# A graph network on one core: second hop in alternating panel order, its diagonal squares turned again from the natural load

### What is the reference?

```python
# layer 0, two hops
for k in range(2):
    agg = adj @ x
    x = tanh(concatenate([agg, x], axis=1) @ W[k])
# layer 1, the transposed product
deg = adj.sum(axis=0) + 1.0
dinv = where(deg > 0, rsqrt(deg), 0.0)
z = dinv[:, None] * (x @ W)
out = relu(dinv[:, None] * (adj.T @ z + z) + b)
# layer 2, three products with the same matrix
terms = [x, L @ x]
for _ in range(2, 4):
    terms.append(2.0 * (L @ terms[-1]) - terms[-2])
out = einsum('kni,kio->no', stack(terms), weight)
# layer 3: 8-head attention over the rows of adj, softmax over neighbours
# and after each layer:
x = layernorm(x + out)
```

### What was edited?

HOP2 runs its panels in the order 0, 7, 1, 6, 2, 5, 3, 4, and inside a row the squares that come from the scratch come first. The eight diagonal squares are no longer loaded from the scratch in HOP2: they are loaded from `adj`, turned by TensorE a second time, and the same load serves `pull_row`. So 16 squares of HOP2 come from the scratch and 20 are turned. The same diff also

- gives the turns of HOP1 four PSUM banks in place of three;
- loads each panel of `x` after one of the first squares and waits for it alone, where all eight were loaded behind the first square and waited for together;
- builds the identity on VectorE in place of GpSimd, and issues the small weight loads from GpSimd in place of ScalarE;
- lets a product that has one square only (a lone one, in PULL and BELOW) alternate the two halves of its PSUM bank, with a second addition on VectorE;
- frees the PSUM bank of a finished sum after one ScalarE copy in place of two, and adds the third product's halves on two engines side by side;
- takes the degrees inside the first row of HOP2, and shifts `pull_column` and `pull_row` among the projections.

```diff
-TURN_BANKS = 3
+TURN_BANKS, MORE_BANKS = 3, 4
...
-ROW_ORDER = {HOP1: range(PANELS), HOP2: (6, 7, 5, 4, 3, 2, 1, 0), CHEB1: range(PANELS - 1, -1, -1),
+ROW_ORDER = {HOP1: range(PANELS), HOP2: (0, 7, 1, 6, 2, 5, 3, 4), CHEB1: range(PANELS - 1, -1, -1),
              CHEB2: range(PANELS), CHEB3: (1, 7, 0, 6, 5, 2, 4, 3)}
...
     if stage == HOP1:
         return list(range(i, PANELS)) + list(range(i))
+    if stage == HOP2:
+        return sorted(range(PANELS - 1, i - 1, -1), key=lambda k: is_again(i, k))
...
+def is_again(i, k):
+
+    return k == i or not is_early(i, k)
+
+
 def is_turned(stage, i, k):
 
-    return stage == HOP1 or stage == HOP2 and not is_early(i, k)
+    return stage == HOP1 or stage == HOP2 and is_again(i, k)
 
 
 def is_kept(stage, i, k):
-    return k < i or is_early(i, k) if stage == HOP1 else True
+    return k < i or is_early(i, k) if stage == HOP1 else not is_early(i, k)
...
-PULL_AFTER = {6: 7, 7: 6, 5: 6, 4: 5, 3: 6, 2: 6, 1: 7}
+PULL_AFTER = {0: 7, 7: 7, 1: 6, 6: 7, 2: 6, 5: 7, 3: 6}
...
-    seq += column_pulls(6) + column_pulls(5) + pulls(0) + column_pulls(4) + column_pulls(3) + column_pulls(2)
-    seq += belows(6) + column_pulls(1) + belows(5) + belows(4) + column_pulls(0)
-    seq += belows(3) + belows(2) + belows(1) + belows(0)
+    seq += column_pulls(6) + column_pulls(5) + column_pulls(4) + pulls(ROW_ORDER[HOP2][-1])
+    seq += column_pulls(3) + column_pulls(2) + column_pulls(1) + belows(6) + belows(5) + belows(4)
+    seq += column_pulls(0) + belows(3) + belows(2) + belows(1) + belows(0)
...
     if stage == PULL:
-        return [(PULL if is_early(i, k) else HOP2, i, k) for k in pair(i, c)]
+        return [(HOP2 if is_again(i, k) else PULL, i, k) for k in pair(i, c)]
...
+def turn_banks():
+
+
+    of, free, last = [], [], {}
+    for square in TURN_LIST:
+        for _ in range(PB):
+            use = len(of)
+            bank = use % (MORE_BANKS if square[0] == HOP1 else TURN_BANKS)
+            of.append(bank)
+            free.append(last.get(bank, -1) + 1)
+            last[bank] = use
+    return of, free
+
+
+TURN_BANK, TURN_FREE = turn_banks()
+
...
-        x_loaded = sem("x_loaded")
+        x_loaded = [sem(f"x_loaded{i}") for i in range(PANELS)]
...
             load(LOAD_LIST[0])
-            for i in range(PANELS):
-                sp.dma_start(rows_of(x0, i), rows_of(x_rows, i)).then_inc(x_loaded, 16)
-            for square in LOAD_LIST[1:]:
+            for n, square in enumerate(LOAD_LIST[1:]):
                 load(square)
+                if n < PANELS:
+                    sp.dma_start(rows_of(x0, n), rows_of(x_rows, n)).then_inc(x_loaded[n], 16)
...
         def _(pool):
-            pool.memset(ident[:, :], 0.0).then_inc(consts_zeroed, 1)
+            for source, w, k in wb_loads:
+                for half in range(2):
+                    pool.dma_start(wb[F * half:F * half + F, w:w + k, F * half:F * half + F], source)\
+                        .then_inc(small_loaded, 16)
+            for i, source in enumerate(rows_loads):
+                pool.dma_start(per_row[:, i, :], source.partition_broadcast(P)).then_inc(small_loaded, 16)
             for i, count in enumerate((heads_read, probs_ready, probs_turned, probs_copied)):
                 pool.memset(lead[:, 2, i:i + 1], 0.0).then_inc(count, 1)
-            pool.wait_ge(consts_zeroed, 1)
-            pool.affine_select(out=ident[:, :], in_=ident[:, :], compare_op=ALU.not_equal, fill=1.0,
-                               base=0, pattern=[[-1, P]], channel_multiplier=1).then_inc(consts_ready, 1)
-            pool.wait_ge(consts_ready, 1)
...
-                    need(pe, evacuated, use - TURN_BANKS + 1)
+                    need(pe, evacuated, TURN_FREE[use])
                     for m in range(PB):
-                        ins = pe.transpose(pe_turn[use % TURN_BANKS][:, m * P:(m + 1) * P],
+                        ins = pe.transpose(turn_bank(use)[:, m * P:(m + 1) * P],
                                            source[:, m, b * P:(b + 1) * P], ident[:, :])
                     ins.then_inc(turned, 1)
...
-                        ins = pe.matmul(bank[side(r), :], vectors[:, k * PB + b, 0, :], slot_of(SLOT[square])[:, b, :],
-                                        start=(b == 0), stop=(b == PB - 1))
+                        lone = len(held) == 1
+                        ins = pe.matmul(bank[side(b if lone else r), :], vectors[:, k * PB + b, 0, :],
+                                        slot_of(SLOT[square])[:, b, :], start=(b <= lone), stop=(b >= PB - 1 - lone))
                 ins.then_inc(multiplied, 1)
...
             def pull_row(i):
 
                 pe.wait_ge(z_ready, ROW_ORDER[HOP2].index(i) + 1)
-                pe.wait_ge(diagonal_raised, ROW_ORDER[HOP2].index(i) + 1)
                 for item in pulls(i):
                     n, bank = SENT_NO[item], bank_of(item)
+                    if item == pulls(i)[0]:
+                        pe.wait_ge(diagonal_raised, ROW_ORDER[HOP2].index(i) + 1)
                     if n == 0:
                         pe.wait_ge(far_taken, FAR_NO[CHEB1, PANELS - 2])
+                        pe.wait_ge(evacuated, PB * PANELS * PANELS)
                     need(pe, sent_taken, n - 1)
+                    held = loads_of(item)
                     for m in range(PB):
-                        for square in loads_of(item):
+                        for square in held:
                             have(square)
-                            ins = pe.matmul(bank[side(square[2]), :], z[:, i * PB + m, :], slot_of(SLOT[square])[:, m, :],
-                                            start=(m == 0), stop=(m == PB - 1))
+                            lone = len(held) == 1
+                            ins = pe.matmul(bank[side(m if lone else square[2]), :], z[:, i * PB + m, :],
+                                            slot_of(SLOT[square])[:, m, :], start=(m <= lone), stop=(m >= PB - 1 - lone))
                     ins.then_inc(pulled, 1)
...
-            pe.wait_ge(x_loaded, 16 * PANELS)
             for i in ROW_ORDER[HOP1]:
                 for at, k in enumerate(columns(HOP1, i)):
                     turn(MULT_NO[HOP1, i, k] + 1)
                     if k == i - 1:
                         pe.wait_ge(rows_taken, ROWS_NO["hop1", k] + 1)
+                    if i == 0:
+                        pe.wait_ge(x_loaded[k], 16)
                     multiply((HOP1, i, k), 0)
                     if at == 0:
                         flip(("x0", i), x0, i)
...
-                if p == 1:
+                if k == PANELS - 1 and i == ROW_ORDER[HOP2][0]:
                     pe.wait_ge(rows_taken, ROWS_NO["hop1", PANELS - 1] + 1)
...
             pull_column(6)
             pull_column(5)
-            pull_row(0)
+            pull_column(4)
+            pull_row(ROW_ORDER[HOP2][-1])
             pulled_rows(7)
-            pull_column(4)
+            pull_column(3)
             pulled_rows(6)
-            pull_column(3)
+            pull_column(2)
             pulled_rows(5)
-            pull_column(2)
+            pull_column(1)
             pulled_rows(4)
             below_rows(6)
             pulled_rows(3)
-            pull_column(1)
+            below_rows(5)
             pulled_rows(2)
-            below_rows(5)
             below_rows(4)
+            pull_column(0)
             pulled_rows(1)
-            pull_column(0)
             swap(1)
             pulled_rows(0)
             below_rows(3, (2, 3))
...
         def _(act):
-            for source, w, k in wb_loads:
-                for half in range(2):
-                    act.dma_start(wb[F * half:F * half + F, w:w + k, F * half:F * half + F], source)\
-                        .then_inc(small_loaded, 16)
-            for i, source in enumerate(rows_loads):
-                act.dma_start(per_row[:, i, :], source.partition_broadcast(P)).then_inc(small_loaded, 16)
+            act.wait_ge(consts_ready, P // QUAD)
+            act.activation(neg_max[:, 0:1], ident[:, 0:1], ACT.Copy)
...
                 await_sums(act, stage, i)
                 act.activation(sums_of(stage, i), pe_near[:, :], ACT.Copy).then_inc(near_taken, 1)
 
+            def take_third(i):
+
+                far = is_far(CHEB3, i, i)
+                half = slice(0, F) if i else slice(0, P)
+                act.wait_ge(multiplied, LAST_OF[CHEB3, i, far] + 1)
+                await_sums(act, CHEB3, i)
+                act.activation(sums_of(CHEB3, i)[half, :], (pe_far if far else pe_near)[half, :], ACT.Copy)\
+                    .then_inc(far_taken if far else near_taken, 1)
+
             def take_halves(stage, i):
 
                 half = sum_side(stage, i)
                 act.wait_ge(multiplied, LAST_OF[stage, i, False] + 1)
                 await_sums(act, stage, i)
-                act.activation(half_of(stage, i)[half, :], pe_near[F:P, :], ACT.Copy).then_inc(halved, 1)
```

(89 more changed lines are left out.)

### What did one profiled run look like?

How to read it: one execution, slowest core, us unless ns; L and a number is a source line. 1 busy time by engine, 2 the same in 40 slices (tenths; PEclk the granted TensorE clock), 3 DMA queues, 4 the chain that set the end, 5 groups by cost and what they waited for, 6 DMA issues and landing times.

```text
span 1068.1 us, 11935 instructions
## 1 busy us (share of the span) xinstructions
PE 943.2 (88%) x4288; PEld 458.6 (43%) x4288; DVE 476.4 (45%) x1320; ACT 261.9 (25%) x715; POOL 68.2 (6%) x78
## 2 busy tenths in 40 slices
PE   3999999999997899998998899999999999989400
PEld 3555555655562344442332343444434444334200
DVE  4777567457443633331475412432124211444357
ACT  2666655555542123231000031100000000011000
POOL 1000000000000000000000010112102200000172
PEclk9999999999999899999999999999999999999755
DMA  9999999999999799999999999999989998994021
GB/s 275 404 400 407 406 405 415 411 411 412 409 426 379 253 391 407 395 410 389 392 390 402 404 421 422 419 372 347 338 299 368 363 350 315 382 422 162 21 44 30
DMA packets 117103, 375.64 MB, mean 352 GB/s; under 512 B 21168, under 2 KB 21168, under 8 KB 89264
## 3 DMA queue, kind: packets, MB, share of 16 engines
q1 hardware_dynamic: 102256, 297.81, 73.1%
q10 hardware_dynamic: 11200, 67.57, 15.3%
q0 software_dynamic: 3584, 9.44, 2.8%
HBM read 305.59 MB, written 69.21 MB: 351 GB/s over the span
## 4 chain that ended last, share of the span: by engine, by line
PE 78%; DMA 9%; DVE 5%; ACT 3%; issue 2%; POOL 2%; SPq 1%; ACTq 0%; POOLq 0%; DVEq 0%
PE pe_far L705 27%; PE pe_near L708 17%; PE pe_turn L678 12%; DMA arena<-in_adj_dram 5%; PE pe_rows L778 5%; PE pe_more L742 3%; PE pe_far L742 3%; PE pe_near L726 2%; PE pe_turn L726 2%; POOL vectors L651 2%; PE pe_far L708 2%; PE pe_turn L754 2%; DMA arena<-turned_scratch 2%; PE pe_flip L771 1%; DMA vectors<-in_x_dram 1%
## 5 line engine op out<-in xcount | busy, mean ns | idle before, releaser
L705 PE MATMUL pe_far<-arena,vectors 128*128 128x512 f32 x672 | 295.4, 593 | 0.6 <-DVE vectors L1467 0.5
L708 PE MATMUL pe_near<-arena,vectors 128*64 128x512 f32 x880 | 216.4, 606 | 8.7 <-ACT sums L1046 5.8
L1030 ACT ACTIVATE arena<-pe_turn 128x512 f32<-128x512 f32 x304 | 173.7, 597 | 123.0 <-PE pe_turn L678 121.7
L705 PEld LDWEIGHTS pe_far<-arena,vectors 128*128 128x128 f32 x672 | 124.8, 191 | 141.8 <-issue 134.4
L678 PE MATMUL pe_turn<-ident,arena 128*128 128x128 f32 x1216 | 164.4, 281 | 21.3 <-POOL ident L629 11.2
L1226 DVE MAX8 top<-arena 128x8 f32<-128x512 f32 x256 | 158.2, 680 | 35.0 <-DMA arena<-in_adj_dram 33.4
L678 PEld LDWEIGHTS pe_turn<-ident,arena 128*128 128x128 f32 x1216 | 136.2, 143 | 74.7 <-issue 43.3
L708 PEld LDWEIGHTS pe_near<-arena,vectors 128*64 128x64 f32 x880 | 57.2, 137 | 111.5 <-issue 91.1
L641 POOL DMA_INDIRECT pulled_sums<-in_adj_dram,cut_no_u x32 | 30.6, 956 | 821.5 <-DVE vectors L1219 600.6
L1454 DVE TENSOR_TENSOR sums<-pe_far,sums 64x512 f32<-64x512 f32 x14 | 9.6, 683 | 150.0 <-PE pe_far L705 150.0
L754 PE MATMUL pe_turn<-arena,vectors 128*64 128x512 f32 x224 | 52.4, 609 | 5.1 <-DMA arena<-in_adj_dram 5.1
(11 more groups left out here) (135 smaller groups left out, 596.2 us busy)
## 6 DMA issues: line engine op xcount, KB each, us to landing
arena<-turned_scratch SPq DMA_DIRECT2D x153, 1024.0 KB, 8.7
arena<-in_adj_dram SPq DMA_DIRECT2D x128, 1024.0 KB, 17.7
turned_scratch<-arena ACTq DMA_DIRECT2D x64, 1024.0 KB, 8.0
vectors<-in_x_dram SPq DMA_DIRECT2D x8, 128.0 KB, 6.4
feats_scratch<-below SPq DMA_DIRECT2D x8, 128.0 KB, 3.5
out_dram<-shared SPq DMA_DIRECT2D x3, 256.0 KB, 2.6
pulled_sums<-in_adj_dram,cut_no_u POOLq DMA_INDIRECT x32, 7.4
vectors<-feats_scratch,neighbour_u POOLq DMA_INDIRECT x32, 2.5
```

The lines of the kernel that those rows point to most:

```text
L705: ins = pe.matmul(bank[:, :], vectors[:, k * PB + b, slot:slot + 2, :].rearrange("p a f -> p (a f)"), tile, start=(first and b == 0), stop ...
L708: ins = pe.matmul(bank[side(b), :], vectors[:, k * PB + b, slot, :], tile, start=(first and b < 2), stop=(last and b >= 2))
L1030: act.activation(tile_of(square)[:, b, :], pe_turn[use % TURN_BANKS][:, :], ACT.Copy, accum_out=total if square[0] == HOP1 else None).then ...
```

### How fast was the old version?

| what | before |
| --- | --- |
| time, median of 3 runs | 1075.73 us (1074.08 to 1078.96) |
| the profiled execution | 1069.94 us, span 1068.1 us |
| TensorE busy | 943.2 us, 88% of the span |
| ScalarE busy | 261.9 us |
| VectorE busy | 476.4 us |
| DMA | 375.64 MB, mean 352 GB/s |
| loads from the scratch / from adj | 153 / 128, 1024 KB each |
| stores to the scratch | 64, 1024 KB each |

### What did the forecast say?

DMA bounds the kernel from the first hop's end to BELOW, then TensorE becomes the bound. Idle time 4 us, lone products 7, start 4, banks and sums 3: together 18 us, 1075.7 to about 1058 us, range 1043 to 1072.

### Faster or slower?

Run time stayed within half a per cent, up by 0.46%.

| what | before | after |
| --- | --- | --- |
| time, median of 8 runs | 1078.13 us (1074.08 to 1079.86) | 1081.79 us (1079.86 to 1083.35) |
| ratio to before | | 1.0046, 95% interval 1.0024 to 1.0069 |
| the profiled execution | 1069.94 us, span 1068.1 us | 1079.86 us, span 1078.1 us |
| TensorE busy | 943.2 us | 941.7 us |
| DMA | 375.64 MB, mean 352 GB/s | 367.27 MB, mean 341 GB/s |

The kernel became slower by half a per cent. The bytes went down as planned, and the rate went down with them.

A forecast was written before the change was run, and what follows sets the result against it.

The forecast's parts named there:

- The DMA engines bound the kernel there, TensorE is close behind: From the first hop's end to the BELOW products: DMA share 1.03 in three stretches, TensorE busy 155.85 of 180 us.
- Eight loads go away, 21 us of transfer: Eight 1.05 MB loads go away, 2.64 us each at 397 GB/s, 21 us of transfer.
- Eight turns come in, 16 us, so TensorE becomes the bound: Eight turns of 2.02 us add 16 us to TensorE, idle about 24 us in the stretches shown; it becomes the bound.
- About 20 of 24 us of idle time go: In the four stretches shown, TensorE sheds about 20 of 24 idle us against 16 of new turns: 4 us won.
- The first row begins with squares stored long ago, which lifts the first stretch: The new first row's long-stored squares should lift the first stretch's DMA share of 0.86; counted within the idle time.
- The start gives 4 us: At the start the 9.64 us wait for x mostly goes, worth 4 us.
- the lone products 7: The eight lone products should drop from twice 0.86 to 0.86 us, worth 7 us.
- banks and sums 3: Freed banks and the shorter sums give 3 us.
- The strongest way to the other side: kept squares leave too few slots; about 1080 us: Squares kept until their pull crowd ten slots; idle stays, turns add 16 us, about 1080 us. Slower by over 0.5%: 0.05.

The follow-up runs named there:

- both parts undone: Changed kernel with the second hop's row order and diagonal squares as before, rest of the diff kept: 1066.03 us, ratio 0.9909 to the kernel before.

### Why was the prediction wrong?

The main cause: the diagonal squares, now loaded once, are kept in the ring from their turn to their pull, beside the others that were kept already, and with the new order nine of the ten slots are held that way by the time that row 1 is done. (With the old order it is eight.) The load queue is served in order: it stood until stored squares of row 1 were used up, one slot at a time, and then until row 0 was pulled. From 345 to 400 us it issued 7 loads, where the same kernel with the new order and the new diagonals undone issued 19. Between the first product of the second hop and the first of layer 2 (the middle, below), the rate fell to 354 GB/s, from 390 in that same kernel. The plainest test is on the old order: with the diagonals turned a second time, giving them up after the turn and loading them again, in place of keeping them, took the ratio to before from 1.0013 to 0.9925. On the new order, one slot more raised the rate to 365 GB/s and took the ratio from 1.0046 to 0.9931, and pulling row 0 three squares sooner gave 0.9962.

- **The DMA engines bound the kernel there, TensorE is close behind.** Right, and it should have decided the rest. What set the end of the middle was how soon the queue could issue its loads, not how many there were: on the old order, with eight loads more and no diagonal kept, it took 342.3 us for 351.9.
- **Eight loads go away, 21 us of transfer.** The bytes went (375.64 to 367.27 MB); the time did not. A saved load would have been worth its transfer only if the queue had had a free slot for the next one. From 360 to 400 us the DMA share was 0.55 at 196 GB/s.
- **Eight turns come in, 16 us, so TensorE becomes the bound.** The work came: in the middle TensorE was busy 314.6 us, against 302.0 with both parts undone, 12.6 more. It was not the bound. With the diagonals turned a second time but given up and loaded again, in the old order, the kernel took 1067.55 us, 1.5 more than with both parts undone (1066.03), which is within the intervals.
- **About 20 of 24 us of idle time go.** This is the step that failed. Idle time of TensorE in the middle was 355.6 - 314.6 = 41.0 us, against 345.1 - 302.0 = 43.1 with both parts undone (336.0 - 307.4 = 28.6 in the short profiled run of before): it stayed, and the turns came on top. It had moved to where the prediction did not look: in the four stretches that it read, idle time fell from 24.2 to 17.0 us, but from 360 to 440 us, left out there, it rose from 1.3 to 15.0 us. When the diagonals were turned but not kept, in the old order, it was 342.3 - 310.9 = 31.4 us in the middle: there the turns did fit into the gaps, as I had supposed.
- **The first row begins with squares stored long ago, which lifts the first stretch.** The stretch was lifted: from 300 to 360 us the DMA share was 0.96 for 0.86. That the new first row did it is not shown, since with both parts undone the share there is 0.98 in the old order. The hole behind it, from 350 us on, was larger.
- **The start gives 4 us, the lone products 7, banks and sums 3.** Together 14; the rest of the diff without the two named parts measured a ratio of 0.9909, about 10 us. The start was undervalued: the first product came 8.7 us sooner, and the first hop's end 9.9. The lone products (of one square only, now in both halves of their PSUM bank) were undervalued as work: one fell from 3.58 to 1.87 us, 1.7 in place of 0.86, so about 14 us for the eight. Of that TensorE's busy time in the middle shows 5.4 us (301.98 with the rest of the diff alone for 307.35 before), at a mean granted clock of 0.96 for 0.98; what they gave in time was not measured alone. The same kind of lone product, of BELOW, in the chains of waits before and after:

```profile
619.78 3.58 PE pe_near L726 x8
632.84 1.87 PE pe_near L757 x8
```

- **The strongest way to the other side: kept squares leave too few slots; about 1080 us.** This is what happened, at 1081.79 us. It got five per cent because I did not count. The squares that a row keeps stand in the program: five of row 0, one of row 7, three of row 1, and the tenth slot for the next.

The two parts do not add up. Ratios to the kernel before, all with the rest of the diff:

| | diagonals loaded twice | diagonals turned again and kept |
| --- | --- | --- |
| order 6, 7, 5, 4, 3, 2, 1, 0 | 0.9909 | 1.0013 |
| order 0, 7, 1, 6, 2, 5, 3, 4 | 1.0254 | 1.0046 |

The two together cost 1.0046 / 0.9909, 1.4% or about 15 us, and the rest of the diff paid for most of it. With the old order, turning and keeping the diagonals costs 1%, most of the 1.4%; the 0.3% between the two orders in that column lies within the intervals. With the new order it is a gain of 2%, because it removes a worse wait: where the diagonal is loaded a second time, VectorE, which adds the identity to it, waited 63.8 us in five waits for that load, and the sums of later rows waited behind it.

The Trainium skill, page "Perfetto Trace Analysis", section "Optimization Strategy", says that consistent bubbles on the engine that should be saturated can mean too little SBUF for the next tile. The trace agrees: between 338 and 400 us the load queue waited five times, 55.1 us in all, for TensorE to finish with a square, and an eleventh slot won 1.1%. The same section says that interleaving stretches with different limits may improve performance. Here, where the new order sets rows that need turns between rows that need loads, it gained nothing in either column of the table; the mixed rows hold their squares at the same time.

What stays open: where the early dip with the old order comes from (147 GB/s from 340 to 360 us with kept diagonals, 189 in the kernel before). It cost TensorE nothing at the time: from 320 to 440 us TensorE was busy 111.0 us with the diagonals kept, and as long with the diagonals turned and given up, where the rate from 340 to 360 us was 341 GB/s. At the late dip it did less: from 480 to 520 us it was busy 30.78 us with them kept and 34.05 with them given up. Open too are why the middle with both parts undone took 9.1 us longer than in the trace of before, how much an eleventh slot gives where nothing more is kept, and whether two or three slots more would turn the saved bytes into time below 1066 us.

### What carries over to other kernels?

When a load is saved by keeping its data, count for every point of the program how many buffers are held and how many loads can still be issued ahead: with a queue served in order, one load without a slot stops all behind it. Count the loads issued in a stretch rather than the time that the queue waits: a queue that is well ahead waits for slots too. In a stretch where DMA is the bound, compare the rate and not the bytes alone: 354 GB/s with fewer bytes lost to 390 GB/s with more. An engine that gets a little work on a late load (the identity on a diagonal) passes that wait on to everything behind it in its own order.

### What did the hardware show that was not expected?

TensorE ran slower after a gap. Two groups of pull products in TensorE's order of time, kernel after, one ahead of a wait of 5.28 us for a load and one behind it, and the stretch around the second (its clock is the third number from the end):

```profile
384.18 3.60 PE L777 MATMUL pe_far<-arena,vectors 128*64 128x512 f32 x16
393.07 5.86 PE L777 MATMUL pe_more<-arena,vectors 128*64 128x512 f32 x16 [5.28 <-DMA arena<-in_adj_dram]
```

```profile
390.00:400.00 10.00, 6.93 (x22) 2.17 (x24) 0.69 (x1) 0.00 (x0) 0.00 (x0) 0.66 0.51 195
```

The granted clock in that stretch (390 to 400 us) was 0.66 on average, a mix of the levels 1.2 and 2.4 GHz. So the sixteen products took 5.86 us for 3.60, and this wait cost 2.3 us more than its own length.
